# A graph network kernel: where TensorE spreads the next block's shifts, and how often it loads tile numbers

**Profiler page.** How to read it: one execution, slowest core, us unless ns; L and a number is a source line. 1 busy time by engine, 2 the same in 40 slices (tenths; PEclk the granted TensorE clock), 3 DMA queues, 4 the chain that set the end, 5 groups by cost and what they waited for, 6 DMA issues and landing times.

```text
span 2741.3 us, 40843 instructions
## 1 busy us (share of the span) xinstructions
PE 2203.8 (80%) x8381; PEld 1236.0 (45%) x8381; DVE 1707.3 (62%) x6436; ACT 725.8 (26%) x2073; POOL 1626.6 (59%) x1658
## 2 busy tenths in 40 slices
PE   5899757777777777737999999999999687777871
PEld 2433345545555555513444445555555343333430
DVE  7599868888888888787200025555545555555557
ACT  0399723333333332112333322222222000000000
POOL 1187064454444454577777437777777677777770
PEclk7899757766666766669999999999999767777665
DMA  1100232222222222314344457766666533333342
GB/s 63 50 1 0 67 89 70 71 75 68 64 70 67 73 69 71 46 37 144 135 147 149 150 164 206 205 202 204 203 205 202 108 104 105 105 104 106 104 102 60
DMA packets 149394, 292.06 MB, mean 107 GB/s; under 512 B 39298, under 2 KB 58100, under 8 KB 149236
## 3 DMA queue, kind: packets, MB, share of 16 engines
q0 software_dynamic: 72448, 165.59, 24.6%
q1 hardware_dynamic: 76788, 124.61, 12.4%
HBM read 178.22 MB, written 111.85 MB: 106 GB/s over the span
## 4 chain that ended last, share of the span: by engine, by line
PE 35%; POOL 7%; DVE 5%; DMA 5%; issue 3%; ACT 0%; DVEq 0%; POOLq 0%; ACTq 0%
PE PS L548 35%; POOL WR L364 7%; DMA WR<-y_table,rows_of 5%; DVE X L816 1%; DVE n L1242 1%; DVE X L813 0%; DVE ACC L813 0%; DVE ACC L1235 0%; ACT ACC L519 0%; DVE ACC L1273 0%; DVE ACC L1274 0%; DVE ACC L1275 0%; DVE ACC L1330 0%; DVE stat L813 0%; PE PS L744 0%
## 5 line engine op out<-in xcount | busy, mean ns | idle before, releaser
L548 PE MATMUL PS<-WR 128*128 128x257 f32 (+3 forms) x2556 | 1007.2, 508 | 193.3 <-DMA WR<-y_table,rows_of 92.0
L364 POOL DMA_INDIRECT WR<-y_table,rows_of x832 | 790.1, 950 | 336.7 <-issue 207.1
L548 PE MATMUL PS<-WR,arena 128*128 128x512 f32 (+1 forms) x2384 | 907.0, 516 | 31.7 <-ACT ACC L519 18.6
L548 PEld LDWEIGHTS PS<-WR 128*128 128x128 f32 (+2 forms) x2556 | 525.8, 234 | 650.7 <-DMA WR<-y_table,rows_of 316.3
L1299 DVE TENSOR_TENSOR ACC<-ACC,PS 128x257 f32 x816 | 346.2, 424 | 449.9 <-PE PS L548 437.1
L368 POOL DMA_INDIRECT order_table<-load,spot x392 | 427.8, 1091 | 240.4 <-issue 124.6
L548 PEld LDWEIGHTS PS<-WR,arena 128*128 128x128 f32 (+1 forms) x2384 | 362.6, 161 | 442.3 <-issue 285.6
L364 POOL DMA_INDIRECT WR<-h_table,idx x208 | 198.4, 954 | 272.8 <-DVE WR L1183 153.2
L364 POOL DMA_INDIRECT arena<-h_table,idx x208 | 198.9, 956 | 200.8 <-DVE WR L1183 150.6
L548 PE MATMUL PS<-ADC,WR 128*128 x832 | 154.0, 322 | 133.2 <-DVE ADC L816 98.4
L813 DVE TENSOR_SCALAR WR<-spots,lo_of 128x128 f32<-128x128 f16 x832 | 257.3, 310 | 0.1
(11 more groups left out here) (207 smaller groups left out, 1747.6 us busy)
## 6 DMA issues: line engine op xcount, KB each, us to landing
y_table<-ACC SPq DMA_DIRECT2D x200, 256.0 KB, 2.0
y_table<-WR SPq DMA_DIRECT2D x200, 256.0 KB, 2.8
WR<-y_table,rows_of POOLq DMA_INDIRECT x832, 3.0
order_table<-load,spot POOLq DMA_INDIRECT x392
WR<-L_gnn_Wf SPq DMA_DIRECT2D x2, 2048.0 KB, 11.1
WR<-L_gnn_Wb SPq DMA_DIRECT2D x2, 2048.0 KB, 12.6
WR<-h_table,idx POOLq DMA_INDIRECT x208, 2.8
arena<-h_table,idx POOLq DMA_INDIRECT x208, 2.8
```

Of the source, the lines that this page charges most:

```text
L364: pool.indirect_dma_start(out=to, out_offset=None, in_=table, in_offset=bass.IndirectOffsetOnAxis(ap=column, axis=0)).then_inc(done, 16)
L548: return pe.matmul(*args, **kw)
```

**Old kernel.**

| what | value |
|---|---|
| median of 3 runs | 2742.73 us (2740.07 to 2745.74) |
| profiled execution, its time and its span | 2743.26 us, 2741.3 us |
| busy over the span: PE, DVE, ACT, POOL | 2203.8, 1707.3, 725.8, 1626.6 us |
| 400 to 1200 us: PE, DVE, ACT, POOL busy | 596.14, 665.76, 247.93, 401.04 of 800 us |
| granted TensorE clock from 400 to 1200 us | 0.69 of full speed |
| DVE work that waited there for TensorE before `ACC` additions | 55.2 us in all |

**Reference program.**

```python
h = (x @ W).reshape(n, HEADS, OUT_DIM)
a_src = jnp.einsum('nhc,hc->nh', h, att_src)
a_dst = jnp.einsum('nhc,hc->nh', h, att_dst)
e = jax.nn.leaky_relu(a_src[src] + a_dst[dst], NEG_SLOPE)
m = jax.ops.segment_max(e, dst, num_segments=n)
e = jnp.exp(e - m[dst])
denom = jax.ops.segment_sum(e, dst, num_segments=n)
alpha = e / (denom[dst] + 1e-16)
out = jax.ops.segment_sum(h[src] * alpha[:, :, None], dst, num_segments=n)
```

**Change tried.** In the last group of every block but the last, TensorE calls `to_edges` of the next group after its second sum rather than at the head of the group, and VectorE takes the three exponent steps of the next group together after its fourth product rather than one after each of the products two to four. And TensorE loads sixteen tile numbers in the first `to_edges` of a block and none in the other three. Nothing of the arithmetic differs.

```diff
--- before.py
+++ after.py
@@ -25,6 +25,7 @@
 LEAD = 15
 LR = 96
 BEFORE = 80
+LATE = 1
 assert T1 % BL == 0 and LR % BL == 0
 HW = D + H
 XW = D + 2 * H
@@ -685,15 +686,18 @@
                     last = pe.transpose(PS[:, 0, to:to + P // 2].bitcast(bf16), ohb[:, (G * g + u) % (2 * BL), :], identb[:, :])
                 last.then_inc(oht_ps, 1)
 
+            tiles = {}
+
             def to_edges(g):
-                tiles = loads(pe, mybir.EngineType.PE, tile_of[0][0:1, G * g:G * g + G], NT - 1)
+                if g % G == 0:
+                    tiles[g // G] = loads(pe, mybir.EngineType.PE, tile_of[0][0:1, G * g:G * g + BL], NT - 1)
                 pe.wait_ge(oht_ready, g + 1)
                 pe.wait_ge(shifted, g // G + 1)
                 if g:
                     pe.wait_ge(z_ready, g)
                 for u in range(G):
                     to = u * 2 * H
-                    mm(PS[:, 1, to:to + 2 * H], ohT[:, u, :], ADC[g // G % 2][:, ds(tiles[u], 1), :].rearrange("p a k -> p (a k)"),
+                    mm(PS[:, 1, to:to + 2 * H], ohT[:, u, :], ADC[g // G % 2][:, ds(tiles[g // G][G * (g % G) + u], 1), :].rearrange("p a k -> p (a k)"),
                        start=True, stop=True).then_inc(adc_done, 1)
 
             def sums(g, u):
@@ -716,7 +720,8 @@
             to_edges(0)
             for g in range(T1 // G):
                 b, q = g // G, g % G
-                if g + 1 < T1 // G:
+                late = q == 3 and b + 1 < NB
+                if g + 1 < T1 // G and not late:
                     to_edges(g + 1)
                 if g + 2 < T1 // G:
                     turn_onehots(g + 2)
@@ -728,6 +733,8 @@
                     ordering(g + LEAD - 2)
                 for u in range(G):
                     sums(g, u)
+                    if late and u == LATE:
+                        to_edges(g + 1)
                     if b + 1 < NB:
                         if q == 0 and u == 3:
                             spread_block(b + 1)
@@ -1182,7 +1190,7 @@
                     rows, to = ring[b % 2][:, G * q + u, :], scaled[:, G * (g % 2) + u, :]
                     tt(to[:, 0:D].rearrange("p (h c) -> p h c", h=H), rows[:, 0:D].rearrange("p (h c) -> p h c", h=H),
                        to[:, D:HW].rearrange("p (h o) -> p h o", o=1).broadcast_to([P, H, HC]), ALU.mult).then_inc(hp_ready, 1)
-                    if u and g + 1 < T1 // G:
+                    if u and g + 1 < T1 // G and not late:
                         z_step(g + 1, u - 1)
                     beside(b, q, u)
                 if q == 2 and b + 1 < NB:
@@ -1190,6 +1198,9 @@
                     largest(b + 1, 10)
                     keep(b + 1)
                     shift(b + 1)
+                if late:
+                    for k in range(3):
+                        z_step(g + 1, k)
                 if q == 3 and b + 3 < NB:
                     decode_sorted(b + 3, 4)
                 if g + LEAD <= T1 // G:
```

**Effect.** Run time went up by 0.70%.

| | median | range | ratio to before |
|---|---|---|---|
| before | 2743.39 us (4 runs) | 2740.07 to 2745.74 | |
| changed | 2762.53 us (4 runs) | 2756.84 to 2767.44 | 1.0070 (1.0047 to 1.0093) |

The changed kernel is 19.1 us slower. Its profiled execution took 2756.84 us (span 2755.1), the fastest of its four, so the two traces differ by 13.8 us only. All of that lies in the attention loop: from VectorE's last product to the end both traces have 1558.7 us.

A forecast was written before the change was run, and what follows sets the result against it. VectorE was taken as nearly always busy in the loop; a loss of 1.1 to 1.5 us a seam less 0.3 for loads gave net 0.9 us times 25, +22 us: 2765 us, range 2722 to 2790.

The forecast's parts named there:

- one load a block instead of four saves 0.3 us a block: TensorE's tile loads: three groups of each block lose theirs, mostly under running matmuls; 0.3 us a block back.
- at most 0.25: TensorE's load of four tile numbers: at most about 0.25 us, from VectorE's 0.97 us gap with 16 loads.
- the late spread makes the exponents late, 1.1 to 1.5 us a seam: At block seams: exponents wait for the later spread and TensorE's four sums end later; 1.1 to 1.5 us lost a seam.
- 2.28 us for two sums and 1.88 for the spread: TensorE at a seam: two sums, then the spread, one after another from 718.7, ending at 722.9 us.
- The first sum's earlier start: TensorE at a seam: first sum at about 718.7 instead of 719.11, giving back at most VectorE's 0.58 us wait.
- the forecast's few tenths from ScalarE: At a seam: ScalarE's exponentials and copies queue behind the exponent steps and may add a few tenths of a us.
- the three exponent steps, taken together behind the spread, need about 0.65 us, and the whole delay is lost: VectorE at a seam: three 0.18 us steps, about 0.65 with waits, end at 723.5; next group about 725.5 instead of 724.37.
- the forecast of +22 us: Whole kernel: net loss of 0.9 us a seam times 25; slower by over 0.2% given 0.65.
- about 30 expected from the orders: Late spread and late exponents over the 25 seams: a loss of 1.1 to 1.5 us each.
- -7 from the loads: Fewer TensorE tile loads over the 25 blocks: 0.3 us a block taken back.
- TensorE keeps the high clock at the seam: Rival: clock 1.0, not 0.50, at seams halves sums and spread; 1.2 us a seam back, 2705 us; faster given 0.24.

**Why the total was right and the sum was not.**

**The main cause of the 19 us is the place of TensorE's sixteen loads.** The changed kernel has them between the second sum and the late spread. With the load alone moved to the head of the group, where TensorE is idle, the kernel took 2743.0 us instead of 2762.5, and with four loads a group and everything else changed 2742.9. In ratios to the kernel before, measured beside each, the place of the load is worth 1.0070 less 1.0012, or 16 us; on one chip, the changed kernel's order against the moved load, it was 22.8 us. One load instruction of sixteen numbers holds TensorE's queue for 1.11 us, one of four for 0.33 us. Behind the second sum the short one hides under the running matmuls, the long one does not: the spread's first weight load comes 0.95 us after the sum's instead of at once, and VectorE's wait for the spread is 1.13 us at the seam looked at instead of 0.55. Its excess over the short load, 0.77 us, reaches the spread's last matmul as 0.57: from the start of the first sum to the end of the spread it is 4.19 us (723.21 to 727.40) with the long load in between and 3.62 (717.21 to 720.83) with it moved ahead. The last group of a block takes 7.65 us on average with the long load there and 7.13 with it moved ahead; a whole block takes 32.01 against 31.40 us, 15 us over 25 of them, which is the whole difference of the two traces (spans 2755.1 and 2739.8 us).

The Trainium skill, "TensorE: Matmul & The Clock Gate", in its table of the engine at the top, says that TensorE can pull weight loads ahead of matmuls in flight. The traces agree: with the short load the spread's weights begin at 717.50 us, under a sum that ends at 718.12; with the long one weights and matmuls begin together, at 725.51 and 725.52.

**Predicted: one load a block instead of four saves 0.3 us a block, as the loads mostly hide. The step that failed.** Its sign was wrong. I priced the loads by their sum over a block, though the change also moved the one that is left to a place where VectorE waits for what TensorE's queue does next. The three that went were indeed hidden, and so worth nothing: with the loads alone changed the kernel took 2740.3 us against 2740.7. Four numbers cost 0.33 us and not "at most 0.25", and the sixteen in one instruction 1.11: the 0.97 us that I scaled down was VectorE's idle time around its own sixteen loads, which take 1.10 us and begin while it still works.

**Predicted: the late spread makes the exponents late, 1.1 to 1.5 us a seam. Right in kind, too large.** The last group of a block did grow by 1.16 us in the changed kernel, from 6.49 to 7.65, but 0.51 of that came from the load. With the load out of the way it grew to 7.13, by 0.65 and not 1.1. The forecast added 2.28 us for two sums and 1.88 for the spread to 4.16. The 1.14 us a sum was read from four sums with waits between them; two in a row take 2.10, and the spread begins under the second and then takes 1.73, so that all three take 3.62. That the changed kernel shows 4.19 is luck: the load made up what the addition had too much. VectorE waited 1.03 us a seam for the spread in the changed kernel, and 0.52 with the load moved ahead. The first sum's earlier start gave back 0.29 us (waits for sums in the last group fell from 0.80 to 0.51), and the forecast's few tenths from ScalarE were 0.28.

The forecast also carried the longer last group forward as a loss of every block. In the first group of the next block it was indeed 0.46 us more, but the second group became 1.2 us shorter (7.83 to 6.64). TensorE's clock was higher there, 0.89 on average instead of 0.73, and VectorE's waits for sums fell from 1.20 to 0.40 us. Within each of these two traces the second group took 6.1 to 6.3 us where its clock was 1.00, which was in 4 of 25 blocks before and in 17 with the late spread and the load moved ahead, and 6.8 us or more elsewhere. That the higher clock makes the difference is the reading of these rows; no run held it fixed. Net, late spread, late exponents and a well placed load cost 1.0012 (0.9997 to 1.0028): nothing that is measured.

**Predicted: the three exponent steps, taken together behind the spread, need about 0.65 us, and the whole delay is lost. The duration was right, the loss was not.** They took 0.68 us at the seam looked at (727.51 to 728.19). But with the spread left early and only the exponents last (and the loads once a block) the kernel took 2724.6 us, ratio 0.9936 (0.9915 to 0.9957): it gained, though its last group was 0.48 us longer than with the exponents between the products. In ratios, the change taken apart step by step is: loads once 0.9997, exponents last 0.9936, spread late 1.0012, load behind the second sum 1.0070. As time that is nothing, -17, +21 and +16 us, each uncertain by some 5 us or more, and for this order of the steps; others were not run. One part gained what another lost, and the forecast of +22 us came out near the measured +19 by luck, from terms that were off in both directions: about 30 expected from the orders, which gave 3 together, and -7 from the loads, which gave +16.

**Held possible, for 2705 us: TensorE keeps the high clock at the seam. It did not.** The clock of the last group was 0.50 in the changed kernel and 0.56 before. With twelve spare matmuls in the idle stretch it was 1.00 under them, fell to 0.50 in the idle time behind, and the kernel took 2762.0 us. Where the clock did rise was in the second group of the next block, as told above.

**Not foreseen: the last block of all.** It has no seam behind it and the same work, but took 20.8 us instead of 14.9, at a clock of 0.51 instead of 1.00. Windows over it, before and then changed:

```profile
1167.80:1182.68 14.88, 11.95 (x62) 7.54 (x61) 12.37 (x42) 3.55 (x8) 11.38 (x12) 1.00 0.02 2
```

```profile
1175.56:1196.36 20.80, 20.09 (x63) 13.87 (x61) 13.21 (x42) 3.55 (x8) 15.61 (x18) 0.51 0.03 2
```

It goes with the late spread, as far as one trace of each kernel can tell. All five kernels with the late spread ran this block below 1.00 (0.51, 0.51, 0.57, 0.57, and 0.82 with four loads a group), all three with the early one at 1.00. The kernel with the load moved ahead and then the one with the early spread and late exponents:

```profile
1159.89:1180.65 20.76, 19.98 (x63) 13.87 (x61) 13.18 (x43) 3.55 (x8) 15.88 (x17) 0.51 0.02 2
```

```profile
1157.74:1172.09 14.35, 11.50 (x61) 7.42 (x61) 12.20 (x43) 3.55 (x8) 11.00 (x12) 1.00 0.03 3
```

So these 5.9 us are in the 13.8 us between the traces of the kernel before and the changed one, but they are not what moving the load took away. Why the clock stays low there, and why late exponents help while the spread is early, stays open.

**What to carry to other kernels.**

In these traces a register load stands in an engine's queue like any other instruction and costs by where it stands: price it by its place and by its count of registers, not by how many are saved in all. When work is moved later on an engine, move what it only needs as preparation (loads of indices, waits that are long met) the other way, into the idle time that the move opened. And take a change with several parts apart before keeping or dropping it: here the late exponents with the spread left early were worth 0.6%, and moving one load took the loss out of the whole.

**What was not expected of the hardware.**

- A load of registers by TensorE's queue from on-chip memory takes 0.332 us for four and 1.106 us for sixteen, which gives, as an estimate from these two sizes, 0.065 us for each further register (0.774 / 12) and about 0.07 on top. The Trainium skill, "Runtime: NRT & Kernel Launch", section "Instruction fetch mechanics", puts a register load, in its case from HBM, at about 200 ns a register. These loads, from a table in on-chip memory, cost 69 ns a register (1106 / 16); for them the measurement decides.
- The same sixteen loads take VectorE as long, 1.10 us at a seam (715.6 to 716.7 in the changed kernel), and cover most of the 0.98 us up to 716.86 for which it stands idle before it folds the maxima.
- TensorE's clock fell from 1.00 to 0.50 within an idle stretch of 2.82 us that followed 2.92 us of solid work. The last block's same work ran at 1.00 in the kernels with the early spread and at 0.51 or 0.57, in 20.0 to 20.8 us, in those with the late one (0.82, and 16.7 us, with four loads a group).
